# Cross attention and feed forward on 8 cores: which products stand behind TensorE's two tests of the weights, and which are jumped to

## The chip, the cores and the metric

One Trainium2 chip, all 8 of its cores. The batch of 32 is split, 4 elements to a core, and the cores exchange nothing. The time is the device time of the slowest core in microseconds, a median over runs.

## What is computed

The reference, cut to what matters. `x` is (32, 112, 256) and the context (32, 375, 256):

```python
x = x + xattn(layernorm(x), ctx)   # 16 heads of 64: q from x, k and v from the context,
                                   # scores clipped to -11..11, softmax, times v, times Wo
h = silu(lin(n, w1)) * lin(n, w2)  # n = layernorm(x); 256 -> 1024
h = gelu(lin(h, h1))               # 1024 -> 1024
h = gelu(lin(h, h2))               # 1024 -> 1024
x = x + lin(h, w3)                 # 1024 -> 256; lin(x, w) = (x @ w.T) * a scale per output
```

All is float32. The feed forward weights that the reference draws are -1, 0 and 1.

## The kernel before

Each engine has one instruction stream, written out by hand. Attention runs in 8 groups of 4 head pairs (`group(t)`): row sums and probability times value of the group before, scores of this group, then projections for later groups. TensorE (PE) works nearly without a pause; ScalarE (ACT) empties banks and does the functions, VectorE (DVE) clips, normalises and splits, SyncE (SP) issues the loads. Float32 products are made as several float32r products of a high and a low part.

For the feed forward products the activations are split in two parts (`a_hi`, `a_lo` and so on), and each product has two passes (`passes`, the matmul at L826). If the weights have no low bits, as -1, 0 and 1 have none, the weights can be read as float32r in one pass each (`views(exact=True)`). If they have, the same products are made in plain float32 (`exact=False`), in which each matmul of the program becomes two weight loads and two matmuls on the engine. So the program looks at the weights. ACT looks at the early ones (w1, w2, h1) and DVE at the late ones (h2, w3) for low bits; PE adds these findings up (`sum_low_bits`, L778), and DVE writes a 0 or a 1 into `inexact` (`set_inexact`).

PE's program then has two tests. At the end of the common part, behind the last three value projections (`project_v`, 18 matmuls at L613), it loads the first flag (L946) and branches (L947) between two complete versions of `feed_forward`. Each version holds the rest of the attention (`last_attention_and_first_products`: L710, L738, L728, L747, L770, then the output projection at L613 in `add_outputs`), the gate products and the first hidden layer `M`. Then it loads the second flag (L939) and branches (L940) between two versions of `last_products`: the second hidden layer `N` (L826 from h2) and the last product (L892 from w3). So the program holds two versions of the first part and four of the last, and one execution runs one of each. When it has run, PE goes to the common end of the block, where each engine drains and all wait for each other (the rows of L471).

With the weights of the reference both flags are 0. Before the change, a flag of 0 makes PE go on with the instruction that stands next: the exact version of each part stands directly behind its test. A branch at the end of the last products (a jump that has L940 as its line) leads over everything that was not run to the common end.

Three loads meet this part. SP issues the eight loads of h2 (L542, 512 KB each) when the last of the value projections is ready, and the load of w3 (L544, 1 MB) behind them. The output goes out in four DMAs, rows 0 and 2 from SP (L547) and rows 1 and 3 from ACT (L1127), and ACT waits for all four at its end.

Of the kernel before, what the change touches and what calls it, by code (L numbers as in the profile page):

```python
# [281 lines left out]
def program(nc, io, out):  # L282
    ff_copy = nc.dram_tensor("ff_copy", [P, FF_COLS], F32, kind="Internal").ap()
    with ExitStack() as ctx:
# [186 lines left out]
        with nc.Block() as block:  # L471
# [121 lines left out]
            def _(pe):  # L593
# [186 lines left out]
                def open_ff(unit):  # L780
                    n = FF_UNITS.index(unit)
                    if n < 3 or n in (6, 7):
                        before = [("T", E - 2), ("S", GROUPS - 1), ("P", GROUPS - 1), None, None, None, ("W", E - 1), ("T", E - 1)][n]
                        wait_emptied(pe, before, frees(before))
                    elif n < 5:
                        pe.wait_ge(last_rden, n - 2)
                    elif n == 5:
                        pe.wait_ge(last_normed, 1)
                    else:
                        before = FF_UNITS[n - 8]  # L790
                        wait_emptied(pe, before, readers(before))
                    return bank(unit)
# [27 lines left out]
                def views(exact):  # L820

                    return (lambda w: w.bitcast(F32R) if exact else w), (lambda a: a if exact else a.bitcast(F32))
# [48 lines left out]
                def hidden(name, w, part, ready, w_of, x_of):  # L871

                    for ms in [(0, 1)] + [(m,) for m in range(2, HC)]:
                        if name == "M" and ms == (HC - 2,):
                            sum_low_bits(1)
                        ps = [open_ff((name, m)) for m in ms]
                        for k in range(HC):
                            if ms[0] == 0:
                                pe.wait_ge(hidden_ready, ready + k + 1)
                            for i, m in enumerate(ms):  # L880
                                made = passes(ps[i], w, part, k, m, slice(0, ROWS), k == 0, k == HC - 1, w_of, x_of)
                                if k == HC - 1:
                                    made.then_inc(unit_ready, 1)

                def last_products(exact):
                    w_of, x_of = views(exact)
                    hidden("N", h2_tile, act_b, MIDDLE, w_of, x_of)
                    ps = [open_ff(("F", r)) for r in range(E)]

                    def down(r, k):  # L890
                        for i in range(2):
                            made = nc.tensor.matmul(ps[r][0:NQ, 0:DIM], x_of(act_a[i][:, k, r * NQ:(r + 1) * NQ]),  # L892
                                                    w_of(w3_tile[:, k, :]), start=k + i == 0, stop=k == HC - 1 and i == 1)
                        return made

                    for k in range(HC // 2):
                        pe.wait_ge(hidden_ready, LAST + k + 1)
                        for r in range(E):
                            down(r, k)
                    pe.wait_ge(hidden_ready, LAST + HC)  # L900
                    for r in range(E):
                        for k in range(HC // 2, HC):
                            last = down(r, k)
                        last.then_inc(unit_ready, 1)
# [28 lines left out]
                def feed_forward(exact):  # L933

                    last_attention_and_first_products(exact)
                    pe.wait_ge(inexact_set, 2)
                    pe.wait_ge(h2_in, 16 * HC)
                    pe.wait_ge(w3_in, 16)
                    late_low = pe.value_load(inexact[0:1, 1:2])  # L939
                    with pe.If(late_low < 1):  # L940
                        last_products(exact=True)
                    with pe.Else():
                        last_products(exact=False)

                pe.wait_ge(inexact_set, 1)
                low = pe.value_load(inexact[0:1, 0:1])  # L946
                with pe.If(low < 1):  # L947
                    feed_forward(exact=True)
                with pe.Else():
                    feed_forward(exact=False)  # L950

            @block.scalar
            def _(act):
# [557 lines left out]
```

## Time and profile before

| what | us |
|---|---|
| median of 3 runs | 233.76 (233.65 to 236.93) |
| profiled execution, its own time | 232.59 |
| span of its slowest core (core 3) | 230.8 |
| spans of all cores | 227.9 to 230.8 |
| PE busy of core 3's span | 221.5 (96%) |

The profiled execution's time is its longest span and 1.8 us around it. Times inside the span are counted from its start. "PEldq" in a row is PE's sequencer, the part that reads the instructions and hands them to the array; "SPq" and "ACTq" likewise. The queues that the page calls "instruction" bring the engines their own programs.

### The profile page before, as it was taken

To read this page: it belongs to the slowest core of one execution; us is meant where nothing else is said; L and a number is where in the kernel's file an instruction comes from. 1 tells how busy PE (TensorE), PEld (TensorE's weight loads), DVE (VectorE), ACT (ScalarE), POOL (GpSimd) and SP (SyncE) were. 2 spreads that over 40 slices of the span, in tenths; PEclk is the share of its full clock that TensorE was granted. 3 is DMA by queue.
4 is the path that set the end of the run, shared out by engine and by line. 5 is a ranking of instruction groups with operands and counts; after the bars stand their busy time and mean duration, and the time that the engine had idled before them with its cause. 6 is when DMAs were issued, how large, how long until landed. Compare 5 with 4: busy or idle time off the path is not lost.

```text
span 230.8 us, 5287 instructions; the slowest of 8 cores (227.9 to 230.8 us)
## 1 busy us (share of the span) xinstructions
PE 221.5 (96%) x2172; PEld 202.4 (88%) x2172; DVE 168.8 (73%) x347; ACT 110.2 (48%) x197; POOL 15.8 (7%) x65
## 2 busy tenths in 40 slices
PE   7999997999999999999999999999999999999990
PEld 7888896898899898998988997999999989999990
DVE  3999599999967999949999388857999731333341
ACT  2478686543632635478486696129651121212200
POOL 2000570002300013000000000000000000000000
PEclk9999999999999999999999999999999999999998
DMA  6999787777667777677685000999100000000002
GB/s 124 258 363 310 215 160 164 160 157 154 145 196 215 231 212 231 184 183 160 136 178 121 3 3 1 229 288 329 70 0 0 3 0 0 0 0 3 0 22 64
DMA packets 13098, 30.41 MB, mean 132 GB/s; under 512 B 1424, under 2 KB 2960, under 8 KB 12816
## 3 DMA queue, kind: packets, MB, share of 16 engines
q1 hardware_dynamic: 12672, 29.68, 49.0%
q10 hardware_dynamic: 400, 0.36, 0.5%
q8 instruction: 19, 0.31, 0.5%
q14 instruction: 7, 0.06, 0.1%
HBM read 29.58 MB, written 11.99 MB: 180 GB/s over the span
## 4 chain that ended last, share of the span: by engine, by line
PE 82%; DVE 8%; DMA 4%; ACT 2%; issue 1%; SPq 1%
PE banks L613 32%; PE banks L826 27%; PE banks L697 8%; PE banks L728 8%; DMA raw_kv_VL<-in_wkv_VL_dram 4%; PE banks L892 3%; ACT probs L1018 1%; DVE ctx_n L1156 1%; PE banks L715 1%; DVE wkv_lo L1338 1%; DVE x_n L1198 1%; DVE x_stats L1186 1%; PE banks L621 1%; DVE sums L1218 1%; DVE folded L1226 1%
## 5 line engine op out<-in xcount | busy, mean ns | idle before, releaser
L1123 ACT ACTIVATE full<-banks,smalls 128x448 f32<-128x448 f32 x16 | 10.0, 635 | 39.3 <-PE banks L826 39.3
L1018 ACT ACTIVATE probs<-banks 128x672 f32<-128x672 f32 x32 | 21.0, 735 | 14.1 <-PE banks L697 14.0
L826 PE MATMUL banks<-b_lo,h 128*128 128x448 f32 x64 | 23.4, 365 | 0.0
L826 PE MATMUL banks<-b_hi,h 128*128 128x448 f32 x64 | 23.4, 365 | 0.0
L826 PE MATMUL banks<-a_hi,ff_early 128*128 128x448 f32 x64 | 23.3, 364 | 0.0
L826 PE MATMUL banks<-a_lo,ff_early 128*128 128x448 f32 x64 | 23.2, 362 | 0.0
L1235 DVE RECIPROCAL oT<-banks 128x448 f32<-128x448 f32 (+1 forms) x8 | 22.2, 2773 | 1.3 <-PE banks L715 1.3
L971 ACT COPY keys<-banks 128x375 f32<-128x375 f32 x32 | 15.0, 472 | 15.5 <-PE banks L613 15.5
L697 PE MATMUL banks<-q_full,keys 64*64 64x112 f32 x768 | 21.6, 260 | 0.0
L697 PEld LDWEIGHTS banks<-q_full,keys 64*64 64x64 f32 x768 | 19.1, 133 | 2.2 <-issue 0.6
L975 ACT COPY v<-banks 128x512 f32<-128x512 f32 x24 | 14.1, 588 | 14.0 <-PE banks L613 14.0
L613 PE MATMUL banks<-ctxT_hi,wkv_hi 128*128 128x376 f32 x60 | 20.4, 339 | 0.1
L613 PE MATMUL banks<-ctxT_hi,wkv_lo 128*128 128x376 f32 x60 | 20.1, 335 | 0.0
L613 PE MATMUL banks<-ctxT_lo,wkv_hi 128*128 128x376 f32 x60 | 20.1, 335 | 0.0
L728 PEld LDWEIGHTS banks<-probs,v 128*64 128x64 f32 x360 | 17.4, 136 | 2.6 <-ACT keys L971 1.4
L613 PE MATMUL banks<-wkv_hi,ctxT_hi 128*128 128x512 f32 x48 | 19.5, 407 | 0.0
L728 PE MATMUL banks<-probs,v 128*64 128x112 f32 x360 | 19.1, 261 | 0.3
L613 PE MATMUL banks<-wkv_hi,ctxT_lo 128*128 128x512 f32 x48 | 18.7, 390 | 0.0
L613 PE MATMUL banks<-wkv_lo,ctxT_hi 128*128 128x512 f32 x48 | 18.7, 390 | 0.0
L1205 DVE TENSOR_SCALAR probs<-probs 128x672 f32<-128x672 f32 x32 | 15.3, 522 | 3.0 <-ACT probs L1018 2.4
L1450 DVE CAST a_hi<-full 128x448 fp32r<-128x448 f32 x8 | 3.1, 393 | 17.6 <-ACT full L1123 17.6
L826 PE MATMUL banks<-f_hi,ff_early 128*128 128x448 f32 (+2 forms) x46 | 14.0, 323 | 0.0
(176 smaller groups left out, 490.6 us busy)
## 6 DMA issues: line engine op xcount, KB each, us to landing
ff_copy<-in_ff_dram SPq DMA_DIRECT2D x44, 256.0 KB, 5.0
ff_early<-ff_copy SPq DMA_DIRECT2D x12, 512.0 KB, 4.9
h<-ff_copy SPq DMA_DIRECT2D x8, 512.0 KB, 10.0
ctx_in<-in_ctx_dram SPq DMA_DIRECT2D x3, 384.0 KB, 14.5
raw_q<-in_wq_dram SPq DMA_DIRECT2D x4, 256.0 KB, 9.6
raw_o<-in_wo_dram SPq DMA_DIRECT2D x1, 1024.0 KB, 14.1
w<-ff_copy SPq DMA_DIRECT2D x1, 1024.0 KB, 16.1
raw_kv_K<-in_wkv_K_dram SPq DMA_DIRECT2D x3, 256.0 KB, 9.6
```

Source lines behind the costliest of these rows:

```text
L613: last = nc.tensor.matmul(out, a, b, start=start and n == 0, stop=stop and n == len(passes) - 1)
L697: last = nc.tensor.matmul(banks[first:first + HALF, slot_bank(g, h), c * NQ:(c + 1) * NQ], keys[rows, m, c * SP_ + first:c * SP_ + first + ...
L728: last = nc.tensor.matmul(ps[h * D:(h + 1) * D, n * NQ:(n + 1) * NQ], v[0:KEYS_IN[c], c, 2 * (g % PAIRS) + h, :], probs[0:KEYS_IN[c], g % ...
L826: made = nc.tensor.matmul(ps[:, cols], w_of(w[:, k, m * P:(m + 1) * P]), x_of(part[i][:, k, cols]), start=first and i == 0, stop=last and ...
L892: made = nc.tensor.matmul(ps[r][0:NQ, 0:DIM], x_of(act_a[i][:, k, r * NQ:(r + 1) * NQ]), w_of(w3_tile[:, k, :]), start=k + i == 0, stop=k ...
L971: nc.scalar.copy(keys[:, m, 0:SK], bank(("K", e, m))[:, 0:SK]).then_inc(act_emptied, 1)
L975: nc.scalar.copy(v[:, c, 8 * half:8 * half + 8, :], bank(("V", e, half, c))[0:SP_, :].rearrange("p (h d) -> p h d", d=D)).then_inc(act_emp ...
L1018: nc.scalar.activation(probs[:, g % PROBS].rearrange("p h c n -> p h (c n)"), banks[0:SP_, first:first + 2, 0:SC * NQ], ACT.Exp).then_inc( ...
L1123: nc.scalar.activation(full[:, m % 2, :], bank((name, m))[:, 0:ROWS], ACT.Gelu, scale=s[:, m:m + 1]).then_inc(act_emptied, 1)
L1205: nc.vector.tensor_scalar(p, p, float(np.exp(-CLIP)), float(np.exp(CLIP)), ALU.max, ALU.min).then_inc(clipped, 1)
L1235: nc.vector.reciprocal(rden[:, cols], bank(("S", t))[:, cols]).then_inc(rden_ready, 1)
L1450: nc.vector.tensor_copy(dst[0][:, m, :], full[:, m % 2, :]).then_inc(hidden_heads, 1)
```

## The change

Both tests are turned round. The flag is asked for being over 0, so that the products for inexact weights stand directly behind the test, and the exact ones stand in the other branch.

```diff
@@ -937,17 +937,17 @@
                     late_low = pe.value_load(inexact[0:1, 1:2])
-                    with pe.If(late_low < 1):
+                    with pe.If(late_low > 0):
+                        last_products(exact=False)
+                    with pe.Else():
                         last_products(exact=True)
-                    with pe.Else():
-                        last_products(exact=False)
 
                 pe.wait_ge(inexact_set, 1)
                 low = pe.value_load(inexact[0:1, 0:1])
-                with pe.If(low < 1):
+                with pe.If(low > 0):
+                    feed_forward(exact=False)
+                with pe.Else():
                     feed_forward(exact=True)
-                with pe.Else():
-                    feed_forward(exact=False)
```

What is executed for the reference's weights is the same instructions in the same order; where they stand in PE's program is not. PE's program has 7,509 instructions of 64 bytes before and after, counted in the built program, and they stand like this (instruction numbers; N and the last product together are "last products"):

| instructions | before | after |
|---|---|---|
| common part, first branch at its end | 0 to 3,396 | 0 to 3,396 |
| first parts for early weights | exact, 3,397 to 4,068 | inexact, 3,397 to 4,508 |
| last products | exact, 4,069 to 4,457 | inexact, 4,509 to 5,281 |
| last products | inexact, 4,458 to 5,230 | exact, 5,282 to 5,670 |
| first parts for early weights | inexact, 5,231 to 6,342 | exact, 5,671 to 6,342 |
| last products | exact, 6,343 to 6,731 | inexact, 6,343 to 7,115 |
| last products | inexact, 6,732 to 7,504 | exact, 7,116 to 7,504 |
| common end | from 7,505 | from 7,505 |

So the path of exact weights before is 0 to 4,457 in one piece, then a jump of about 3,050 instructions. After, it is 0 to 3,396, a jump of 2,275 instructions, 5,671 to 6,342, a jump of 774, and 7,116 to the end in one piece.

The list of PE's instructions reads the same before and after, because it tells neither the numbers of a branch's target nor the type of an operand; what follows a test in it is the exact version before, the inexact one after. At the first test, PE, end of the common part (`sums`, `ones`, `probs` and `v` are tiles of the attention's last group):

```order
L613 MATMUL banks<-wkv_hi,ctxT_lo 128x512
L946 TENSOR_LOAD inexact
L947 COMPARE_AND_BRANCH
L710 MATMUL banks<-sums,ones 64x112 x4
L738 MATMUL banks<-probs,ones 64x112 x12
L728 MATMUL banks<-probs,v 64x112 x12
```

Before, the branch goes on to the L710 that stands next; after, that one belongs to the inexact version, and the one that is run stands behind the following piece. The end of the first version's last products and what stands next to it (`w` is w3, `a_hi` and `a_lo` the two parts of the activations):

```order
L892 MATMUL banks<-w_118,a_hi 112x256
L892 MATMUL banks<-w_118,a_lo 112x256
L942 UNCONDITIONAL_BRANCH
L710 MATMUL banks<-sums,ones 64x112 x4
L738 MATMUL banks<-probs,ones 64x112 x12
L728 MATMUL banks<-probs,v 64x112 x12
```

Before, this second L710 begins the inexact version; after, it is instruction 5,671, the start of the exact one. At the second test (`b_hi` and `b_lo` are the activations of N, `h` is h2):

```order
L826 MATMUL banks<-a_hi,ff_early 128x448
L826 MATMUL banks<-a_lo,ff_early 128x448
L939 TENSOR_LOAD inexact
L940 COMPARE_AND_BRANCH
L826 MATMUL banks<-b_hi,h_117 128x448
L826 MATMUL banks<-b_lo,h_117 128x448
```

Here too the row behind the branch is the exact product before and the inexact one after; the exact one then stands 774 instructions on.

## Rows read from the trace of the kernel before

**Rows 1.** Chain of waits of the whole span, core 3: start us, us, what
```profile
139.13 4.32 PE banks L613 x18
143.45 0.53 PE banks L710 x8
143.99 1.16 PE banks L738 x24
145.15 1.16 PE banks L728 x24
146.30 1.16 PE banks L747 x24
...
147.80 2.83 PE banks L613 x24
...
150.66 0.44 DVE x L1282
...
154.21 30.79 PE banks L826 x168
...
217.67 7.54 PE banks L892 x64
```

**Rows 2.** Lines L947 and L940 on cores 3, 2, 0: ns min/median/max, first and last start
```profile
core 3 of [0, 1, 2, 3, 4, 5, 6, 7], span 230.8 us
...
L947 PEldq COMPARE_BRANCH  x1: 95/95/95, 142.0 to 142.0; - x1
L940 PEldq COMPARE_BRANCH  x2: 65/1806/3546, 188.5 to 222.9; - x2
...
core 2 of [0, 1, 2, 3, 4, 5, 6, 7], span 230.4 us
...
L940 PEldq COMPARE_BRANCH  x2: 65/1672/3278, 188.3 to 222.7; - x2
...
core 0 of [0, 1, 2, 3, 4, 5, 6, 7], span 228.0 us
...
L940 PEldq COMPARE_BRANCH  x2: 65/1922/3778, 188.0 to 222.5; - x2
```

**Rows 3.** DMA queues of the page: packets, MB, share of 16 engines
```profile
q8 instruction: 19, 0.31, 0.5%
```

**Rows 4.** Windows, core 3: us, busy time (x) of five engines, clock, DMA share, GB/s
```profile
209.50:209.75 0.25, 0.25 (x3) 0.24 (x2) 0.20 (x1) 0.00 (x0) 0.00 (x0) 1.00 0.33 66
223.75:224.00 0.25, 0.25 (x5) 0.25 (x4) 0.22 (x2) 0.00 (x0) 0.00 (x0) 1.00 0.28 66
142.00:143.00 1.00, 1.00 (x6) 0.84 (x5) 0.93 (x6) 0.59 (x1) 0.00 (x0) 1.00 0.00 0
146.00:147.00 1.00, 1.00 (x26) 1.00 (x22) 1.00 (x3) 0.00 (x0) 0.00 (x0) 1.00 1.04 299
228.25:228.50 0.25, 0.00 (x0) 0.00 (x0) 0.00 (x0) 0.00 (x0) 0.00 (x0) 1.00 0.23 66
229.00:230.00 1.00, 0.00 (x0) 0.00 (x0) 0.00 (x0) 0.00 (x0) 0.00 (x0) 0.55 0.05 7
```

**Rows 5.** Line L542, the loads of h2: issues, and time to landing
```profile
L542 SPq DMA_DIRECT2D h<-ff_copy x8: 334/436/758, 143.5 to 147.2; - x8
...
DMA to landing us min/median/max: 4.5/10.0/14.0
```

**Rows 6.** Timeline of PE at the second test: start us, us
```profile
191.37 0.36 PE L826 MATMUL banks<-a_lo,ff_early 128*128 128x448 f32 x1
191.56 0.37 PE L826 MATMUL banks<-b_hi,h 128*128 128x448 f32 x1
```

**Rows 7.** Common end (L471): core 3, landing of its output, and last row core 0
```profile
L471 ACTq COMPARE_BRANCH  x1: 33/33/33, 230.4 to 230.4; - x1
...
DMA to landing us min/median/max: 1.8/2.3/4.2
...
L471 ACTq COMPARE_BRANCH  x1: 33/33/33, 227.6 to 227.6; - x1
```

## Prediction

> **What bounds the kernel now.** I read the chain of waits first [rows 1]. It is PE from end to end: products, one short chain of DVE in between (from 150.66, the last rows' normalisation, while PE has gate products to do), then L826 and L892 without a gap until 225.2. Whatever makes PE stand between 139 and 225 us comes out at the end, unless it falls into that piece of DVE. The arithmetic of this path does not change, so the next view is the two lines of the tests [rows 2]. A branch that goes on with the next instruction costs PE's sequencer 95 ns (L947, at 142.0) and 65 ns (L940, at 188.5). The second L940 of each core is the jump to the common end, and it lasts 3,546 ns on core 3, 3,278 on core 2, 3,778 on core 0. These rows carry the whole forecast: going on is nearly free, jumping far takes 3.3 to 3.8 us.
>
> Why it takes so long is seen in the queue that brings instructions [rows 3]: 19 packets and 0.31 MB, so 16 KB each, which is 256 instructions of 64 bytes. I call that a page. In the quiet stretches each shows by itself [rows 4]: 66 GB/s for 0.25 us, at 209.5 for instance. At the jump of 222.9 one starts after 223.75, and the jump ends at 226.5. So: about 1 us to the packet, about 1 us of packet, about 1.5 us until PE goes on. A second packet follows at 228.25, behind the end of the jump: the page after the target is asked for only when PE goes on. Nothing more follows, so PE holds about two pages, the one that it runs and the next.
>
> **The first jump, at 142.0.** Its 2,275 instructions are nine pages, so the target is not there. DMA is idle from 142 to 143 [rows 4], so I take the shortest of the three times, 3.3 us: PE's sequencer goes on at 145.3. What is queued behind the branch is all of PE's work. The array has its last value product until 143.45 [rows 1], so L710 starts at some 145.45 instead of 143.45: 2.0 us lost. Bounds: 0 if the page were present, 2.5 with the longest jump of rows 2.
>
> **The page behind the target.** This is the larger part. PE starts a new page every 256 instructions. To find where, I take the fetch at 209.5 [rows 4], which was asked for 1 us earlier. N began at 191.56 with one matmul each 0.2 us [rows 6], so at 208.5 the array was 83 pairs of weight load and matmul into N, at instruction 4,238. The sequencer runs ahead of it: the branch at 188.5 lies 3.06 us, or 15 pairs, before the product behind it, so it was near 4,270, which leaves 174 over 256. The target, 5,671, is then some 120 instructions into its page, and 135 are left. L710, L738 and L728 are 56 pairs, 112 instructions; with some waits and the first 9 pairs of L747's 24 the page is used up. Before, PE ran these until 146.75 (146.30 and 9/24 of 1.16).
>
> The next page is asked for at 145.3, and by then SP has issued the loads of h2: eight from 143.5 to 147.2, which land 4.5 to 14.0 us after issue, 10.0 in the median [rows 5], at 299 GB/s [rows 4]. Four of them stand ahead of the request. At 0.52 MB each a load takes 1.75 us at that rate, so three end at 149.8 and four at 151.5, counted from 144.5, 1 us after the first issue. The page can come as fast as at the jump (packet ended 2 us after the request, at 147.3) or as late as the median load (155.3). I take the queue's order, a packet that starts between three and four loads and nearer to four, at 151.1, and ends at 152.1, and 1.5 us more: PE goes on at 153.6. At that point it is 153.6 - 146.75 = 6.9 us behind, the 2.0 of the first jump included. In the trace of before the same fetch meets the same loads without a loss, because it is asked for a whole page ahead.
>
> After this the row of DVE work from 150.66 needs the output projection that PE makes behind the stall (147.80 before), so it moves by as much and gives nothing back. The loads of h2 do not depend on PE's second part and come no later.
>
> **The clock.** PE stands from 143.45 to 145.45 and again from some 149 to 153.6. At the end of the run, where PE had been idle since the last L892, its granted clock was still 1.00 at 228.25, the upper level of 2.4 GHz, and 0.55 on average between 229 and 230 [rows 4]; so a stall can bring the lower level, 1.2 GHz. Behind it stand half of L747 and the output projection, 0.6 + 2.8 us of PE work [rows 1], which would take twice that for as long as the level stays low. Bounds 0 and 3.4 us; I take 2.0, a little over the middle, because PE is idle twice here and the row shows idleness followed by the lower level.
>
> **The second jump, at 188.5 of before.** 774 instructions are three pages. The branch was taken 3.06 us before the array ran out [rows 2, 6], so a jump of 3.3 us costs 0.3 us. By the count above, a new page begins 24 instructions, 12 pairs or 2.4 us, ahead of this branch, so the fetch of a page that won't be used is under way. If the jump waits for it (3.3 us long, so 0.9 us behind the branch), it costs 1.2 us, with the longest jump 1.7. I take 0.8, near the middle. Behind the second target 225 instructions are left, over 20 us at N's pace, and the loads are over, so the page behind it is in time.
>
> The Trainium skill ("Runtime: NRT & Kernel Launch", Instruction fetch mechanics) says that the instruction memory has two lines of 16 KiB with sequential prefetch, and that a taken branch out of that window waits for a DMA; rows 2 to 4 agree. The same section gives PE 128 KiB, 2,048 instructions; by that the second jump would find its page and cost 0 in place of 0.8, the first not.
>
> **The end.** Now ACT's last wait ends at 230.4 on core 3 and at 227.6 on core 0, 7.5 and 5.1 us after the jump of each [rows 2, 7]. The difference is in the rows after 228: the second page of the jump comes at 228.25, and the last bytes of the output move behind it, from 229 on at 7 GB/s [rows 4]; one output DMA takes 4.2 us where the median is 2.3 [rows 7]. On core 0 the output had landed first. After the change the exact products are last, PE runs into the common end without a jump, and its last page is fetched in the middle of N. The wait that goes is the one on that output; what is late next is the output without the page. Core 3 would end at 228.4, the latest of the cores at about 228.5, in place of 230.8: -2.3 us (bounds -2.7, and 0 if the bytes were late for another reason).
>
> **Sum.** 6.9 + 2.0 + 0.8 - 2.3 = +7.4 us. On the profiled execution's 232.6 that is 240.0. The median of the runs is 233.8, 1.2 above it, and I carry the difference to the median: 241.2.
>
> **Rivals.**
> - *The second page is in time.* If the page behind the target is fetched with it, or passes the loads, the first jump costs 2.0, the clock nothing, the second 0.5, the end gives 2.3: +0.2, 234.0. For it: the packets of rows 4 took about 1 us once they began. It decides from the point where the page comes before 149, when the array has run what it has. Against: at the jump of before the second packet came 1.8 us behind the end of the jump, at 228.25, and not with the first.
> - *The jumps cost nothing* and the end alone changes: -2.3, 231.5, faster by 1.0%. This decides if a taken branch finds its page, that is if its time is under the 1.5 us (143.45 - 142.0) that the array has left. Rows 2 speak against it, three jumps of three. The Trainium skill ("Advanced Engine Details and Errata", Control Flow Timing) gives some 51 ns for an unconditional branch and 108 ns for a compared one; the rows of branches that go on agree, the taken one of 3,546 ns does not.
> - *More is late.* If all eight loads of h2 and that of w3 go ahead of the page, it comes at the end of these 5.2 MB, 17.5 us after 144.5, so PE goes on at 164.5, 17.8 late: +18.3, 252.
> - *The exact products don't move*, as the compiler could set the blocks otherwise: the built program shows them moved, so I give this nothing.
>
> **How the numbers follow.** Forecast 0.80, 241.2 with its own range 237 to 246 (three loads ahead, the clock held and the second jump at 0.3: +3.5; five loads ahead, the whole price of the clock and 1.7: about +12). The second page in time 0.11, jumps free 0.02, more late 0.07. The range 236.5 to 247 leaves out the rivals and a little of the forecast, about 2 in 10. Within 2% (about what a measurement of this kernel can tell from no change) ends at 238.4: the rival at 234.0, the free jumps and a tenth of the forecast lie within, so 0.20; faster by over 2% would have to be under 229.1, 0.01; slower 0.79.
>
> **What would show it.** Right: the one row of L947 with some 3,300 ns in place of 95; a gap of PE ahead of L710 near 143.5 to 145.4 and a longer one inside L747 from 149 to about 153.6, which no engine's semaphore ends; the compare row of L940 with 3,300 to 4,800 ns and under 1.6 us of gap before N; no row of a jump at the end and the cores' ends within 0.6 us of each other. Wrong: L947 near 100 ns, no gap inside L747, or a span of core 3 that still has the output 2 us late. A granted clock below 1 after 149 us shows the clock's term, none refutes it.

## The result, and the profile after

The kernel after took 241.96 us in the median (240.17 to 263.33 over 7 runs) where the kernel before took 233.65 (233.04 to 237.32) beside it: a ratio of 1.035, 95% interval 1.031 to 1.039. So it is slower by 8.3 us; the forecast was 7.4 more, 241.2. The executions of 263.33 and 245.06 us after, and of 236.93 and 237.32 before, count as a slower state that any kernel here falls into at times, and the ratios, here and below, leave such executions out. The profiled execution took 241.72, its slowest core is now core 5 with a span of 239.9, and the spans of the eight run from 232.4 (core 7) to 239.9. All that follows on "after" is core 5 unless another core is named; before is core 3.

The chain of waits of the kernel after, at the first test and from there to the end (start us, us, what; compare [rows 1]):

```profile
139.04 4.33 PE banks L613 x18
...
143.99 1.40 issue
145.39 0.60 PE banks L710 x8
146.00 1.69 PE banks L738 x24
147.69 2.24 PE banks L728 x24
149.93 1.00 PE banks L747 x20
150.92 3.25 issue
154.17 0.64 PE banks L747 x4
154.81 0.57 PE banks L770 x2
155.38 5.02 PE banks L613 x24
...
163.98 30.77 PE banks L826 x168
...
202.16 0.92 issue
203.08 26.17 PE banks L826 x128
229.25 7.53 PE banks L892 x64
```

Three stretches called "issue" are new: one ahead of L710, one inside L747, one inside the last L826. No engine's semaphore ends them. Between them the same matmuls take longer: L738 and L728 had 1.16 us each, L613 had 2.83, and here they have 1.69, 2.24 and 5.02. The two tests say where the first and third stretch come from. Lines L947 and L940 in the kernel after, cores 5 and 0 (duration ns min/median/max, first and last start; compare [rows 2]):

```profile
core 5 of [0, 1, 2, 3, 4, 5, 6, 7], span 239.9 us
...
L947 PEldq COMPARE_BRANCH  x1: 3359/3359/3359, 141.9 to 141.9; - x1
...
L940 PEldq COMPARE_BRANCH  x1: 4527/4527/4527, 198.4 to 198.4; - x1
core 0 of [0, 1, 2, 3, 4, 5, 6, 7], span 237.4 us
...
L947 PEldq COMPARE_BRANCH  x1: 3859/3859/3859, 141.7 to 141.7; - x1
...
L940 PEldq COMPARE_BRANCH  x1: 3639/3639/3639, 196.7 to 196.7; - x1
```

The two branches of 95 and 65 ns have become jumps of 3.3 to 3.9 us at the first test on all eight cores, and of 3.5 to 4.8 us at the second. L940 now has one row instead of two: the jump to the common end is gone.

The granted clock stands in the windows of the same core (us, then busy time of PE, PEld, DVE, ACT, POOL, then clock, DMA share, GB/s; compare [rows 4]):

```profile
145.00:146.00 1.00, 0.61 (x13) 0.64 (x15) 0.00 (x0) 0.00 (x0) 0.00 (x0) 1.00 0.94 274
147.00:149.00 2.00, 2.00 (x26) 2.00 (x24) 2.00 (x3) 0.00 (x0) 0.00 (x0) 0.50 0.86 213
...
155.00:160.00 5.00, 5.00 (x25) 5.00 (x25) 1.19 (x5) 0.60 (x2) 0.00 (x0) 0.50 1.03 321
160.00:161.00 1.00, 1.00 (x9) 1.00 (x7) 0.54 (x2) 0.00 (x0) 0.00 (x0) 0.95 1.02 360
```

0.50 is the lower level, 1.2 GHz. It is granted twice: behind the first stretch without work (147 to 149) and behind the second (155 to 160). In both, PE is busy all the time and simply does half as much. Meanwhile DMA moves h2 at 213 to 360 GB/s, which is the crowd that the page has to pass. The page of the profile counts 21 instruction packets where [rows 3] had 19, which fits a path that now touches more pages in part.

The common end, line L471 on core 5 (compare [rows 7]):

```profile
L471 ACTq COMPARE_BRANCH  x1: 33/33/33, 239.6 to 239.6; - x1
```

L892 ends at 236.8 (229.25 + 7.53) and the span at 239.9, so the tail is 3.1 us long. Before it was 5.6 (217.67 + 7.54 = 225.2, to 230.8).

With these rows the difference of the two spans closes, core 5 after against core 3 before:

| term | forecast | measured | from |
|---|---|---|---|
| late behind 20 of the 24 pairs of L747 | +6.9 (behind 9 of them) | +6.9 | 154.17 against 147.27 (146.30 + 20/24 of 1.16) |
| from there to L826 of the gates | +2.0 | +2.9 | 163.98 - 154.17 = 9.8 against 154.21 - 147.27 = 6.9 |
| gates to the end of N | +0.8 | +1.8 | 229.25 - 163.98 = 65.3 against 217.67 - 154.21 = 63.5 |
| behind L892 | -2.3 | -2.5 | 3.1 against 5.6 |
| sum | +7.4 | +9.1 | 239.9 - 230.8 |

### The profile page after: what moved, and what is told of

Read it like the earlier page. It is cut to its first block, busy times and chain, and to the rows that moved or that the text cites. A ratio compares the mean times of both kernels' runs of the same rounds, so it can differ in the third digit from the quotient of the medians.

```text
span 239.9 us, 5286 instructions; the slowest of 8 cores (232.4 to 239.9 us)
## 1 busy us (share of the span) xinstructions
PE 225.8 (94%) x2172; PEld 206.1 (86%) x2172; DVE 169.1 (70%) x347; ACT 110.5 (46%) x197; POOL 16.0 (7%) x65
## 4 chain that ended last, share of the span: by engine, by line
PE 82%; DVE 10%; issue 3%; ACT 2%; DMA 2%; DVEq 0%; ACTq 0%
PE banks L613 32%; PE banks L826 26%; PE banks L728 8%; PE banks L697 8%; PE banks L892 3%; DMA ctx_in<-in_ctx_dram 2%; DVE ctx_n L1156 1%; ACT probs L1018 1%; PE banks L621 1%; DVE wkv_lo L1338 1%; PE banks L715 1%; PE banks L738 1%; PE banks L747 1%; DVE sums L1215 1%; DVE x_n L1198 1%
## 5 line engine op out<-in xcount | busy, mean ns | idle before, releaser
L826 PE MATMUL banks<-b_hi,h 128*128 128x448 f32 x64 | 23.4, 366 | 1.6 <-ACT full L1123 1.6
L826 PE MATMUL banks<-b_lo,h 128*128 128x448 f32 x64 | 23.4, 365 | 0.0
L826 PE MATMUL banks<-a_hi,ff_early 128*128 128x448 f32 x64 | 23.3, 364 | 0.0
L826 PE MATMUL banks<-a_lo,ff_early 128*128 128x448 f32 x64 | 23.2, 362 | 0.0
L728 PEld LDWEIGHTS banks<-probs,v 128*64 128x64 f32 x360 | 18.6, 142 | 2.6 <-ACT keys L971 1.4
L728 PE MATMUL banks<-probs,v 128*64 128x112 f32 x360 | 20.3, 270 | 0.3
L613 PE MATMUL banks<-ctxT_hi,wkv_hi 128*128 128x376 f32 x60 | 20.4, 340 | 0.0
L613 PE MATMUL banks<-ctxT_lo,wkv_hi 128*128 128x376 f32 x60 | 20.1, 335 | 0.0
L613 PE MATMUL banks<-ctxT_hi,wkv_lo 128*128 128x376 f32 x60 | 20.1, 335 | 0.0
L613 PE MATMUL banks<-wkv_hi,ctxT_hi 128*128 128x512 f32 x48 | 19.5, 407 | 0.0
L613 PE MATMUL banks<-wkv_hi,ctxT_lo 128*128 128x512 f32 x48 | 18.8, 391 | 0.0
L613 PE MATMUL banks<-wkv_lo,ctxT_hi 128*128 128x512 f32 x48 | 18.7, 390 | 0.0
L1205 DVE TENSOR_SCALAR probs<-probs 128x672 f32<-128x672 f32 x32 | 14.8, 506 | 3.0 <-ACT probs L1018 2.2
L826 PEld LDWEIGHTS banks<-b_hi,h 128*128 128x128 f32 x64 | 12.0, 188 | 2.9 <-ACT full L1123 1.9
```

The costliest lines, as they stand in the source:

```text
L613: last = nc.tensor.matmul(out, a, b, start=start and n == 0, stop=stop and n == len(passes) - 1)
L728: last = nc.tensor.matmul(ps[h * D:(h + 1) * D, n * NQ:(n + 1) * NQ], v[0:KEYS_IN[c], c, 2 * (g % PAIRS) + h, :], probs[0:KEYS_IN[c], g % ...
L826: made = nc.tensor.matmul(ps[:, cols], w_of(w[:, k, m * P:(m + 1) * P]), x_of(part[i][:, k, cols]), start=first and i == 0, stop=last and ...
L1205: nc.vector.tensor_scalar(p, p, float(np.exp(-CLIP)), float(np.exp(CLIP)), ALU.max, ALU.min).then_inc(clipped, 1)
```

## The experiments

Each ratio is to the kernel before, run beside it on the same chip, with its 95% interval. The expectations of e1 to e4 are given in us and start from the 233.7 of the first runs; beside e1 to e4 the kernel before took 232.74, so they stand 1 us too high.

### One test turned at a time

The theory: the first test carries nearly all of it, through the jump, the page behind the target and the clock. The rival: each test costs about the same, a jump each.

The edit of the second test alone, from the kernel before:

```diff
-                    with pe.If(late_low < 1):
+                    with pe.If(late_low > 0):
+                        last_products(exact=False)
+                    with pe.Else():
                         last_products(exact=True)
-                    with pe.Else():
-                        last_products(exact=False)
```

And of the first alone:

```diff
-                with pe.If(low < 1):
+                with pe.If(low > 0):
+                    feed_forward(exact=False)
+                with pe.Else():
                     feed_forward(exact=True)
-                with pe.Else():
-                    feed_forward(exact=False)
```

> Only the second test is turned round. Theory (four terms: the first jump's own page, the page behind its target that waits behind the loads of h2 and the low clock it brings, the second jump, and the end without a jump): PE goes on through the first test, jumps 774 instructions at the second, and still jumps to the common end, so the second jump's 0.4 to 1.6 us are paid and the end is as late as before: 234.1 to 235.3 us, L947 at 95 ns, the row of L940 at 3,300 ns or more, the latest core's output still waiting behind a page. Rival (the end is shorter because the second version of the last products is not jumped over): 231.5 to 232.5.

> Only the first test is turned round; the exact last products stand behind their test and a jump of 770 instructions leads from them to the common end. Theory: the whole cost of the first jump (2.0 us, the page behind the target, the clock) and no second jump, but the jump at the end is back with its two pages: 243 to 245 us, above the changed kernel, with a gap ahead of L710 and one inside L747, and an output that waits for a page on some cores. Rival (the cost of the change is spread over both tests, and the end depends on how far the last jump goes): 238 to 240.5.

Measured: the second alone 233.46 us, ratio 1.002 (1.000 to 1.005); the first alone 241.1, ratio 1.033 (1.028 to 1.039). In the second alone, L940 takes 3,317 to 3,721 ns on the eight cores, a jump of 774 instructions that misses on every core, and yet PE stands only 0.2 to 0.6 us ahead of N, because the branch is taken some 3 us before the array runs out:

```profile
core 7 of [0, 1, 2, 3, 4, 5, 6, 7], span 228.8 us
...
L940 PEldq COMPARE_BRANCH  x1: 3721/3721/3721, 188.0 to 188.0; - x1
```

The Trainium skill ("Runtime: NRT & Kernel Launch", Instruction fetch mechanics) gives PE 2,048 instructions, by which this jump would have found its page; the rows differ, eight cores of eight, and the measurement decides. The two lines of 16 KiB that the section also names agree with the rows.

With 1 us off both expectations, the second alone lies inside the theory's range, and the first alone came out 1 to 3 us under the theory's number and 1.6 over the rival's, so its number decides for neither. The theory's mechanism is there. The timeline of its slowest core, PE around the first test (start us, us, then what was idle before):

```profile
core 3 of [0, 1, 2, 3, 4, 5, 6, 7], span 240.1 us
...
148.08 1.17 PE L747 MATMUL banks<-probs,v 128*64 128x112 f32 x20
154.57 0.64 PE L747 MATMUL banks<-probs,v 119*64 119x112 f32 x4 [5.33 <-issue]
```

The gap inside L747 is 5.33 us on this core and 1.5 to 3.7 on the others. The ends tell why the end's term came out smaller than expected: this kernel still jumps to its common end, but on cores 0, 2, 4 and 6 the span ends 3.2 us behind L892, as in the kernel after, and on cores 1, 3, 5 and 7 it ends 4.6 to 5.4 us behind (4.65 on the slowest, core 3). So the late output is not tied to the jump alone; whether the second page meets the output differs from core to core, and what decides it is not shown. One test alone and the other do add up to 1.035, but that is of slowest cores, and not a sum of terms.

### The end: the exact products alone

This kernel (e3) leaves out the products for inexact weights and both branches. From the kernel before:

```diff
-                    with pe.If(late_low < 1):
-                        last_products(exact=True)
-                    with pe.Else():
-                        last_products(exact=False)
+                    last_products(exact=True)
...
-                with pe.If(low < 1):
-                    feed_forward(exact=True)
-                with pe.Else():
-                    feed_forward(exact=False)
+                feed_forward(exact=True)
```

> The inexact versions and both branches are left out; the flags are still made and loaded. PE runs straight to the end. Theory: nothing changes until the last product, and the last output no longer waits behind a page: 231.0 to 231.8 us, all cores' spans within 1 us of each other and none with an output row 2 us late. Rival (the output is late for another reason, for instance the queue of ACT): 233.3 to 234.

Measured: 230.78 us, ratio 0.992 (0.989 to 0.996). All eight spans lie between 227.8 and 228.5; before, five of eight lay at 230.4 to 230.8 and three at 227.9 to 228.2. Nothing runs faster here, only the jump and its second page are gone. That is the end's term, 1.8 us of the run's time (0.8%).

That the output waits for the page itself shows in the packets of the kernel before. On core 3 the fourth output (L1127, issued at 226.15) moves its bytes until 227.6. Its last eight packets follow only from 229.23 on, behind the second page's packet (228.32 to 229.24). The output's queue between 229.2 and 230.8:

```profile
q10 hardware_dynamic: 8, 0.01, 3.0%
```

On all five late cores, and on the four late cores of e2, the last of these packets ends 0.66 to 0.68 us behind the end of the page's packet. On the early cores the output is through before that packet ends.

### The page behind the target: hold the loads, or move the page

Two edits that take the same stall away from different sides. In e4, SP issues the loads of h2 only when PE has run L747, so that the page behind the target meets no load; e5 is the kernel before with the same wait. In e6 the loads stay, and the exact first part is moved in PE's program to a multiple of 256 instructions, so that the next page is needed later.

The line that e4 (from the kernel after) and e5 (from the kernel before) add, on SP ahead of L542:

```diff
+                sp.wait_ge(last_pv, LAST_PAIRS)
```

And the one that e6 adds to the kernel after:

```diff
                 with pe.If(low > 0):
                     feed_forward(exact=False)
+                    pe.addr_align(256, offset=0, max_nops=0)
                 with pe.Else():
```

> The changed kernel, but SP issues the loads of h2 only when the last probabilities times values have run (some 6 us later), so the page behind the first target meets idle DMA engines. Theory: that page comes 3.3 us after PE goes on, at 148.6, before the array runs out; the gap inside L747 goes and with it the most of the low clock; the first jump's 2.0 and the second's 0.4 to 1.6 stay, the end keeps its gain: 233.5 to 236. Rival (the second stall belongs to the jump itself and comes whatever the loads do): 241 to 242.5 with the same gap inside L747.

> The kernel before, with the same holding of h2's loads as in the run before this one (SP waits for the last probability-times-value products ahead of them). The control of that run. Theory (the holding gave back what the page behind the target had cost, and is no gain by itself): here PE's pages come in time anyway, no gap appears or goes, and the time is that of the kernel before or a little over it, ratio 1.000 to 1.006, the little because DVE sees the weights of h2 some 4 us later. Rival (the loads disturb something else of this stretch, and holding them is a gain in any kernel): ratio 0.99 or less.

> The kernel after, with the first exact part moved in PE's program so that it begins at a multiple of 256 instructions; both jumps stay, the loads of h2 are as in the kernel after. Theory (the gap inside L747 is a page that ends there and whose successor stands behind the loads): with 256 instructions ahead of the next page, not about 100 to 160, PE needs it only at some 154 to 156 us, when it is there, so the gap inside L747 goes on every core. What stays is the gap of 2.0 to 2.5 ahead of L710, the lower clock behind it on some cores (up to 1.9), the second jump (0.3 to 1.6) and the end (-2.3): +0.5 to +3.5, ratio 1.002 to 1.015. Rival (the gap has to do with the loads or with what L747 reads, not with where the page ends): it stays in L747, ratio 1.03 to 1.04.

Measured: e4 236.16 us, ratio 1.017 (1.009 to 1.024); e5 232.48, ratio 1.0005 (0.9985 to 1.0024); e6 236.3, ratio 1.014 (1.011 to 1.017). In both e4 and e6 the stretch inside L747 is gone on all eight cores, and the one ahead of L710 (L711 in e4) is still there with 1.95 to 2.6 us. In e6 the page itself comes no earlier (its packet starts at 149.3 to 151.5 on the eight cores, at 147.5 to 151.9 in the kernel after); it is not needed yet. So the page behind the target costs time only because two things meet: it is needed early, and it stands behind the loads. Taking away either is enough, and held loads alone are worth nothing (e5). e6 came out in its range, e4 above its 233.5 to 236. The theory had the low clock mostly gone with the second gap, but on cores 1, 4 and 6 it came behind the first gap alone. And holding the loads has a price of its own in e4: on cores 0 and 2 PE waits 0.3 and 0.6 us, at 173 and 175 us, for DVE's `a_lo`, because the held loads land late and DVE's look at them (L1307) falls in between. PE around the first test in e4, core 0 (timeline; the line numbers are one higher):

```profile
145.52 0.60 PE L711 MATMUL banks<-sums,ones 128*64 128x112 f32 x8 [2.17 <-issue]
...
148.24 1.35 PE L748 MATMUL banks<-probs,v 128*64 128x112 f32 x24
```

All 24 of the last products are in one row. The DMA queues of the same core between 145.5 and 149 show the page by itself: one packet, and no load beside it.

```profile
DMA packets 1, 0.02 MB, mean 5 GB/s; under 512 B 0, under 2 KB 0, under 8 KB 0
...
q8 instruction: 1, 0.02, 2.5%
```

What e6 has left over the kernel before, 1.4%, is the first jump, the clock and up to 0.8 us at the second jump, less what the end gives back. The chain of waits of e6 on core 0 and on core 7, from L710 to the first gate product:

```profile
core 0 of [0, 1, 2, 3, 4, 5, 6, 7], span 232.8 us
...
145.62 0.91 PE banks L710 x8
146.54 2.24 PE banks L738 x24
148.78 1.42 PE banks L728 x24
150.20 1.16 PE banks L747 x24
...
158.10 30.78 PE banks L826 x168
core 7 of [0, 1, 2, 3, 4, 5, 6, 7], span 230.3 us
...
144.91 0.60 PE banks L710 x8
145.51 1.16 PE banks L738 x24
146.67 1.16 PE banks L728 x24
147.82 1.16 PE banks L747 x24
...
155.73 30.78 PE banks L826 x168
```

From L710 to L826 core 7 takes 10.82 us, as before (154.21 - 143.45 = 10.76), and core 0 12.48. Between 146 and 149 the granted clock is 0.50 on core 0 and 1.00 on core 7 (windows of cores 0 and 7), so the lower level alone costs 1.7 us here:

```profile
146.00:149.00 3.00, 3.00 (x36) 3.00 (x35) 2.42 (x3) 0.00 (x0) 0.00 (x0) 0.50 1.02 231
146.00:149.00 3.00, 3.00 (x63) 2.85 (x60) 2.95 (x5) 0.19 (x1) 0.00 (x0) 1.00 0.99 239
```

The lower level was granted on cores 0 to 4 (0.50 to 0.68 in these 3 us) and not on 5 to 7, with gaps ahead of L710 of 1.97 to 2.51 us on the ones and 2.01 to 2.30 on the others: the length of the gap does not tell which.

### Ask for the page ahead of the jump

```diff
                     if t == GROUPS - 1:
+                        hints.append(pe.mark_branch_hint_location())
                         sum_low_bits(0)
...
+                for loc in (hints[0], hints[2]):
+                    test = [i for i in loc.bb.instructions if "CompareAndBranch" in type(i).__name__][-1]
+                    bass.BassInstruction(test).branch_hint(loc)
```

And of e8, from the kernel before, where the hint stands behind N and ahead of the last product:

```diff
                     ps = [open_ff(("F", r)) for r in range(E)]
+                    if exact:
+                        hints.append(pe.mark_branch_hint_location())
...
+                jumps = [i for i in hints[0].bb.instructions if "UnconditionalBranch" in type(i).__name__]
+                bass.BassInstruction(jumps[-1]).branch_hint(hints[0])
```

> The one before (first exact part at a multiple of 256 instructions) with a hint to PE's sequencer ahead of each of the two jumps, some 40 and 70 instructions before the branch, that names the target. Theory (both jumps cost what it takes to fetch the target's page, and an early request takes it away): the rows of L947 and L940 fall from 3,300 ns and more to some 100 to 300 ns, the gap ahead of L710 goes and with it the low clock, the end stays as after, so 231 to 232 where before has 233.7: ratio 0.988 to 0.995. Rival (a taken jump costs 3.3 us for another reason, such as the emptying of the sequencer, or the hint does nothing): rows of L947 stay at 3.3 us, ratio as without hints, 1.002 to 1.015.

> The kernel before, with a hint ahead of its last product that names the target of the jump to the common end; nothing is turned round. Theory of the end (the output is late because the second page of that jump is fetched while the last output moves): the target's page comes some 7 us before the jump, the jump falls from 3.3 to 3.8 us to under 0.5, the page behind it is asked for before the last output, and the cores of 230.4 to 230.8 fall to some 228.5: ratio 0.988 to 0.995. Rivals: the hint brings only the target's page and the second one still meets the output, or does nothing: ratio 0.998 to 1.002 with cores that still end 2 us apart.

Measured: e7 234.73 us, ratio 1.009 (1.007 to 1.011), inside the rival's range and not the theory's, although one of the two hints worked. Its rows of the first hint, the first branch and the second branch on core 0:

```profile
L805 PEldq BRANCH_PREFETCH_HINT  x1: 45/45/45, 138.3 to 138.3; - x1
...
L951 PEldq COMPARE_BRANCH  x1: 3577/3577/3577, 141.9 to 141.9; - x1
...
L944 PEldq COMPARE_BRANCH  x1: 360/360/360, 190.8 to 190.8; - x1
```

The second branch falls from 3,339 ns (e6, the same core) to 360, on all eight cores, and no core has a gap ahead of N any more. The first stays at 3.3 to 3.9 us. e8 came to 231.02, ratio 0.994 (0.991 to 0.997): the jump to the common end falls from 3,546 ns to 342 on core 3, and that core's last wait on the output ends at 228.1 instead of 230.4 [rows 7]:

```profile
L944 PEldq COMPARE_BRANCH  x2: 65/204/342, 188.6 to 223.0; - x2
...
L471 ACTq COMPARE_BRANCH  x1: 33/33/33, 228.1 to 228.1; - x1
```

So a taken branch is not slow in itself, its page is; and the end's theory holds a second time, by another edit than e3.

Why was the first hint lost? The theory: another page was just on its way. The rival: a hint for this branch does nothing. e9 and e11 have it behind two of the last three `project_v`, e10 behind one of them, and e12 ahead of all, in the last group:

```diff
                     if t:
                         sum_rows(t - 1)
+                        if t == GROUPS - 1:
+                            hints.append(pe.mark_branch_hint_location())
                         pv(t - 1)
```

e10 and e11 move the page borders as well, with waits for what has long come, two to an instruction: e10 with 120 in one place, ahead of the first `transpose_ctx`, and e11 with ten at three places of each of the first seven groups:

```diff
+                        for _ in range(10):
+                            pe.wait_ge(ident_set, 2)
```

> The run with both hints, with the first hint moved 24 instructions later, from ahead of the sums of the low bits (138.3 us there, 3.6 ahead of the branch) to behind two of the three last value projections. Theory A (the first hint was lost because the page behind the one that ran was just on its way, a packet from 138.1 to 139.4, and PE's sequencer asks for one page at a time): now no page is on its way, a packet of the target starts some 1.1 us after the hint, ahead of the branch's end, the branch falls from 3.3 us and more to 1.5 to 2.5, the gap ahead of L712 from 2.0 to under 0.6, no lower clock behind it; ratio 0.990 to 0.998. Rival B (a hint for this branch does nothing, because of its distance or because it stands in another block): the branch stays at 3.3 us and more, ratio 1.006 to 1.011. Rival C (it counts how early it is asked for, and later is worse): a ratio over 1.011.

> The run with both hints, with two edits: 60 instructions that wait for what has long come, at the start of PE's program, so that every page border of the common part comes 60 instructions earlier, and the first hint behind the first of the three last value projections. Theory A (one page at a time): the page behind the running one now starts some 0.8 us earlier and is there when the hint comes at some 139.3, so the target's packet starts at about 140.4, the branch takes under 1.5 us, no gap ahead of L712, no lower clock, no gap at the second test, no late end: ratio 0.988 to 0.994, faster than the kernel before by the whole of the end's 2.3 us less what the 60 instructions cost at the start (0 to 1 us). Rival B (a hint for this branch does nothing): the branch stays at 3.3 us, ratio 1.006 to 1.012.

> The run with both hints, with 105 instructions that wait for what has long come spread over the first seven groups (15 to a group, where PE's sequencer is ahead of the array), so that the page border ahead of the first branch comes 105 instructions earlier, and the first hint behind two of the three last value projections. In the two runs before this the hint stood 0.2 to 1.2 us behind the start of the packet of the page behind the running one; here it should stand 2 us or more behind it. Theory A (the first hint was lost because another page was still on its way): a packet of the target starts 1.1 us after the hint and ahead of the branch, the branch falls under 2.5 us, the gap ahead of L712 under 0.6, no lower clock behind it, ratio 0.990 to 0.997. Rival B (a hint for this branch does nothing wherever it stands): the branch stays at 3.3 us and more, no packet between hint and branch, ratio 1.006 to 1.015.

> The run with both hints, with the first one moved ahead of the last group's probability times value, at some 133 us, behind the packet of the page behind the running one (130.8 to 131.7) and ahead of the page border at 137. Theory A with two pages (the hinted page takes the place of the one that stands next): a packet of the target at some 134.4, then PE's sequencer stands at the border at 137 for 3.3 us, because the page there is gone, and again at the branch: the ratio is over 1.02. Theory A with more than two pages: a packet at 134.4, one of the page at the border or behind it, a branch under 1 us, ratio 0.990 to 0.996. Rival B (a hint for this branch does nothing): no packet at 134.4, branch 3.3 us, ratio 1.006 to 1.011.

Measured: e9 234.35 us, ratio 1.008 (1.006 to 1.010), and e11 235.39, ratio 1.011 (1.008 to 1.015), both with a first branch of 3.3 to 3.9 us and a gap of 2.05 us or more ahead of L712: the theory's numbers missed twice, and the rival's held. e10 took 255.8, ratio 1.101 (1.098 to 1.104), and says nothing on the hint's price: the 60 instructions made PE stand 3.0 to 4.3 us ahead of the product that starts at 11.2 us, and on cores 4 to 7 the mean granted clock of the run was 0.86 to 0.87; its first branch took 3.1 to 3.9 us all the same. e12 took 231.13, ratio 0.993 (0.990 to 0.996), with a first branch of 477 to 483 ns, no gap at either test and spans of 227.6 to 229.9. So the hint does work for this branch, and the rival falls; it works when it is given earlier.

How it works there was expected by neither theory: no packet follows the hint. The hint of core 3 in e12, and the DMA queues of that core from 132 to 138 us:

```profile
L800 PEldq BRANCH_PREFETCH_HINT  x1: 50/50/50, 131.7 to 131.7; - x1
...
DMA packets 0, 0.00 MB, mean 0 GB/s; under 512 B 0, under 2 KB 0, under 8 KB 0
```

From 138 to 142 there is one:

```profile
q8 instruction: 1, 0.02, 2.1%
```

That is the time at which, without a hint, the page that stands next in the program is fetched, and it is the only instruction packet of PE between the hint and the branch on every core. Since the branch found its target, this packet must be the target's: the hint was kept, and took the place of the next page at the border. In e7, e9, e10 and e11 the hint came behind the last border ahead of the branch, from 0.2 us ahead of the start of a packet to 2.5 us behind it, and nothing was fetched until the branch. In e8 and at the second test of e7, more than 4 us after a packet, the fetch began 1.0 to 1.7 us behind the hint. A hint that comes too soon behind another page's fetch waits for the next border: that fits every placement in these runs, but it is read from them afterwards, and where between 2.5 and 4.2 us the limit lies was not tried. A rival is left. All hints that were lost stand 6 to 19 matmuls of the program (3.1 to 3.8 us) ahead of their branch, all that worked 33 to 91 (7.2 to 10.4 us), so they could have been lost for being too near it, and no run separates the two. For the first reading speaks that the hint of e12, the farthest of all, started no fetch at once either; it came 1.0 to 1.5 us behind the start of a packet.

## Why the prediction was right, and where it was not

**The first jump**, 2.0 with bounds of 0 and 2.5: right. The gap ahead of L710 is 2.03 us on core 5 and 1.97 to 2.53 on the eight.

**The page behind the target**, 6.9 in all: the size was right by luck, as two errors of some 0.5 us cancel. The forecast took 135 instructions to be left in the target's page, so that the array would be out of work at the first 9 of L747's 24 products. On all eight cores it stopped behind 20: 56 + 20 pairs, 152 instructions, and with the three waits and one more weight load 156. The step that failed is the count of where a page begins, from the fetch at 209.5, which was 21 instructions or some 11 pairs off. PE's sequencer was taken to be 15 pairs ahead of the array; its row of L938 in the kernel before, at 188.0, stands 18 pairs (3.6 us) ahead of N's first product, and where the rest of the error lies is not shown.

PE goes on at 154.17 on core 5 and at 150.0 to 153.7 on the others, on six of eight within 0.7 us of the 153.6 that the queue's order gave. Its parts fit less well. The forecast put the packet behind nearly four loads (1.6 to 2.1 MB) at 299 GB/s. On core 5 it starts at 151.87, and the loads had moved 1.73 MB by then, at 237 GB/s from 144.5 on. The queue of the loads, core 5 from 143 to 151.87:

```profile
q1 hardware_dynamic: 467, 1.73, 76.3%
```

On the eight cores it was 1.3 to 1.9 MB, although four or five loads (2.1 to 2.6 MB) had been issued by the end of the jump. So the page comes late among the loads, but it does not wait for all that were issued ahead of it. That the page is asked for only when the jump ends shows behind the second jump, when the loads have landed: its packet starts 0.7 to 1.0 us after the jump's end on all eight cores. e4 and e6 show the mechanism: without the loads, or with the page border elsewhere, the stall is gone.

**The clock**, 2.0 with bounds of 0 and 3.4: the right mechanism, too small by 0.9 on core 5. It was put behind the second stall. On four cores (1, 3, 5 and 6) it fell behind the first gap of 2 us already, and part of that cost nothing: while the page is not there, a slower PE only reaches the same stall later, which is why the second gap is 1.5 to 3.2 us on these cores and 3.7 to 4.3 on cores 0, 2 and 4. Core 7 kept the full clock and has 1.5, as its page came 2.4 us ahead of all others. What counts is the clock behind the page, and it was low on cores 0, 1, 2, 4 and 5.

**The second jump**, 0.8 with bounds of 0.3 and 1.7: 1.8 on core 5, just outside, with a gap of 1.6 ahead of N; core 6 has 1.85, the six others 0.4 to 0.8. The same count of the page's start is behind it. The fetch of the useless next page was forecast to begin 24 instructions ahead of the branch on every core; with the border some 21 instructions later it begins almost at the branch: cores 3, 5 and 6 show its packet, and on core 3 that one had ended before the branch. On core 5 there are two packets between 197.5 and 201.5, on core 0 one:

```profile
q8 instruction: 2, 0.03, 4.0%
...
q8 instruction: 1, 0.02, 1.8%
```

So 4,527 ns on core 5 against 3,639 on core 0 is the wait behind that packet; core 6, with two packets as well, has 4,787. Where it is in the way, it delays the jump by about 1 us, as forecast. That the cores would differ was not forecast.

**The end**, -2.3: right, -2.5, shown by e3 and e8. The reason given, a second page that meets the last output, is borne out by the output's last packets. But a jump need not lead to it, as cores 0, 4 and 7 before and four cores of e2 show.

**The sum** was 1.7 short on the profiled executions (9.1 against 7.4) and 0.9 on the medians (8.3 against 7.4). The two terms that were too small are the clock and the second jump. Of the rivals, the second page in time is what e4 and e6 made true: it comes not to +0.2 but to +3.3 (1.4% of 233.65, e6). The clock, which that rival had at nothing, is 1.7 of the difference, as it falls after the first gap alone. Free jumps and more late did not happen.

Of the kernels that keep both versions, e8 and e12 beat both, 0.6% and 0.7% under the kernel before. e12 has both tests turned round, as the kernel after has; with the exact first part at the start of a page and the targets asked for in time, the change costs nothing and the end's gain is left. The two intervals overlap, so neither can be called the better.

## What to carry to other kernels

A branch that is taken out of the pages that an engine holds costs what its page costs, here 3.3 us and more on PE, so what usually runs should stand directly behind the test, or be asked for early enough. Look past the jump itself: the page behind the target is asked for late, and if that request falls behind a burst of loads it can cost more than the jump. And a price that falls on one of eight cores is the price of the run, so a term that depends on where a page border lies should be given bounds for both sides of the border, not for one.

## What was not expected of the hardware

- The granted clock fell to 0.50 after PE had stood for only 2.0 to 2.5 us: on 4 of 8 cores in the kernel after and 5 of 8 in e6, where it cost 1.7 us.
- Beside loads at 213 to 360 GB/s, PE had its second page only 5.5 to 8.9 us behind the end of the first jump (core 7, 144.5 to 150.04; core 5, 145.3 to 154.17). Beside none, that page's packet lies between 145.5 and 149 (e4, core 0).
- A branch with its page asked for takes 342 to 483 ns, between the 65 to 95 of one that goes on and the 3,100 to 3,900 of one that misses (4,500 and 4,800 behind another page's packet).
- A hint given up to 2.5 us behind the start of another page's packet started no fetch of its own (e7, e9 to e12); given ahead of a page border, it took the place of the page that stands next (e12).
- The last eight packets of an output stood still until an instruction page's packet had ended, and cost the run 1.8 us (core 3 before; e3).
